# Matmuls over constants while TensorE waits, in a graph network with two mixtures of experts

## The edit

A function `warm(n)` waits until the next work bank is free and issues n matmuls of the constant `ones` by itself into it (512 columns each, from 128 columns read four times). It does not take the bank: the next user writes over it. Thirteen calls are put ahead of places where TensorE waits, 414 matmuls in all.

```diff
+            def warm(n):
+
+                k = w[0]
+                pe.wait_ge(work_drained, k - 2)
+                for _ in range(n):
+                    pe.matmul(bank_w(k)[:, :], ones[:, :],
+                              ones[:, :].unsqueeze(1).to_broadcast([128, KD, 128]), start=True, stop=True)
...
+            warm(24)
             pe.wait_ge(flags_ready, 1)
...
+            warm(18)
             transpose("T1", U, ln_out, NT * LN_OUT["x1"])
             pe.wait_ge(work_drained, WORK["LG"])
             logits("LG", 0, G0)
+            warm(8)
             transpose("T2", Z, z_done, 0)
...
             hidden(0, 6, 1, NT)
+            warm(8)
             pe.wait_ge(gates_ready, 1)
...
+            warm(14)
             hidden(0, 6, NT, 8)
...
             hidden(3, 11)
+            warm(6)
             pe.wait_ge(bt_in[0], 16)
...
             second(3, 13)
 
+            warm(90)
             transpose("T3", U, ln_out, NT * LN_OUT["x2"])
...
             conv(0, 14)
+            warm(48)
             transpose("T4", U, xs_src, NT)
             conv(1, 16)
 
+            warm(92)
             transpose("T5", Z, xs_src, 2 * NT)
             pe.wait_ge(work_drained, WORK["LR"])
             logits("LR", 36, NX)
+            warm(8)
             pe.wait_ge(work_drained, WORK["LRB"])
             logits_back("LRB", logT[0], NX)
+            warm(16)
             pe.wait_ge(sel_ready, 1)
...
             pe.wait_ge(acc_drained, ACC["END"])
+            warm(70)
             pe.wait_ge(items_ready, 1)
...
             gather(16)
+            warm(12)
             with pe.Fori(0, n_items) as i:
```

## What the kernel has to compute

```python
x = x + _L0_gnn_ref(_layernorm(x), W_rel, b_rel, W_self, b_self, src, dst, edge_type, node_type)
x = x + _L0_ffn_ref(_layernorm(x)[None], ...)[0]   # 4 groups x 8 experts, all computed, gated, a norm per group
x = x + _L1_gnn_ref(_layernorm(x), edge_index, ...) # two mean-aggregating convolutions with norms
x = x + _L1_ffn_ref(_layernorm(x)[None], ...)[0]    # top 2 of 8 experts, 512 -> 2048 -> 512, gelu
```

```python
h = layernorm(x); logits = h @ w_r.T + b_r
topk_vals, topk_idx = top_k(logits, 2); gates = softmax(topk_vals)
hid = gelu(h @ W1[e] + b1[e]); y = hid @ W2[e] + b2[e]
out = x + sum(gates * y[topk_idx])
```

## Where the time went without the edit

| What | Value |
|---|---|
| time, median of three runs | 1118.9 us |
| the profiled execution: time, span | 1121.38 us, 1119.5 us |
| TensorE matmul busy | 909.8 us (81%) |
| VectorE, ScalarE, GpSimd busy | 710.5, 444.7, 328.2 us |
| chain of waits: TensorE, VectorE, issue, GpSimd | 62%, 16%, 9%, 5% |
| mean granted TensorE clock | 0.886 of full speed |
| TensorE's idle before transposes (line 700), for U of line 1000 / Z of line 1029 / U of line 1451 | 37.2 (3 waits) / 23.5 / 12.9 us |
| TensorE's idle before line 918, for the gathered rows | 21.0 us |

### One profiled run, no edit

One profiled execution on the slowest core, in us unless ns is written; L12 is line 12 of the kernel. 1 busy time (PEld: TensorE's weight loads), 2 busy tenths in 40 slices (PEclk: granted clock), 3 DMA queues, 4 the chain that ended last, 5 costly groups with the idle time before them and its releaser, 6 DMA issues.

```text
span 1119.5 us, 16924 instructions
## 1 busy us (share of the span) xinstructions
PE 909.8 (81%) x5505; PEld 791.7 (71%) x5506; DVE 710.5 (63%) x1316; ACT 444.7 (40%) x753; POOL 328.2 (29%) x159
## 2 busy tenths in 40 slices
PE   3969897999778998739588160999999999999980
PEld 2747796888568885539377130998899999989970
DVE  7892587775687676893664870485375585555582
ACT  2221486543213431131120401475365675646660
POOL 4232200000001554220300145254254464443454
PEclk9989898999798997969899555699699999999995
DMA  7221200000495331120200016585466686656554
GB/s 233 72 76 38 76 0 1 1 1 1 170 364 156 102 99 57 37 95 1 94 1 1 0 44 212 194 275 197 154 204 244 208 286 217 225 187 219 181 181 138
DMA packets 48650, 141.02 MB, mean 126 GB/s; under 512 B 7769, under 2 KB 8150, under 8 KB 48350
## 3 DMA queue, kind: packets, MB, share of 16 engines
q1 hardware_dynamic: 38354, 125.17, 32.5%
q10 hardware_dynamic: 5772, 10.12, 2.7%
q0 software_dynamic: 4480, 5.14, 1.7%
HBM read 118.65 MB, written 21.75 MB: 125 GB/s over the span
## 4 chain that ended last, share of the span: by engine, by line
PE 62%; DVE 16%; issue 9%; POOL 5%; DMA 3%; ACT 2%; DVEq 1%; ACTq 0%; POOLq 0%; SPq 0%
PE bank L682 50%; PE bank L773 7%; DVE stats L980 2%; POOL BIG L395 2%; POOL wsp L395 2%; DVE HB L1391 1%; DVE Z L1025 1%; PE bank L700 1%; DVE BIG L973 1%; DMA U<-in_wmoe 1%; DVE HB L1128 1%; POOL BIG L428 1%; PE bank L902 1%; DMA BIG<-og_rows,slot 1%; PE bank L837 1%
## 5 line engine op out<-in xcount | busy, mean ns | idle before, releaser
L682 PE MATMUL bank<-BIG 128*128 128x512 f32 (+5 forms) x1443 | 247.6, 332 | 0.0
L682 PEld LDWEIGHTS bank<-BIG 128*128 128x128 f32 (+2 forms) x1443 | 218.8, 193 | 24.3
L391 POOL TENSOR_TENSOR wsp<-raw,wsp 128x1024 fp32r<-128x1024 f32 x36 | 90.7, 2537 | 443.9 <-ACT wsp L443 443.9
L395 POOL TENSOR_TENSOR wsp<-raw,wsp 128x1024 fp32r<-128x1024 f32 x40 | 96.5, 2415 | 216.7 <-ACT wsp L443 130.5
L682 PE MATMUL bank<-wsp,BIG 128*125 128x512 f32 (+1 forms) x612 | 156.2, 406 | 4.6 <-DVE BIG L973 3.4
L682 PEld LDWEIGHTS bank<-BIG,wsp 128*128 128x128 f32 x1080 | 142.7, 208 | 9.8 <-issue 7.8
L682 PE MATMUL bank<-BIG,wsp 128*128 128x256 f32 (+1 forms) x1080 | 142.9, 296 | 6.9 <-issue 6.9
L443 ACT ACTIVATE wsp<-raw 128x1024 fp32r<-128x1024 f32 x112 | 115.0, 1055 | 76.1 <-PE bank L682 73.9
L682 PEld LDWEIGHTS bank<-wsp,BIG 128*125 128x125 f32 (+1 forms) x612 | 115.1, 192 | 33.1 <-issue 5.3
L682 PE MATMUL bank<-wsp,XT 128*125 128x512 f32 x480 | 116.5, 405 | 5.0 <-issue 3.2
L682 PEld LDWEIGHTS bank<-wsp,XT 128*125 128x125 f32 x480 | 91.7, 192 | 29.3 <-issue 4.2
(11 more groups left out here) (208 smaller groups left out, 1078.7 us busy)
## 6 DMA issues: line engine op xcount, KB each, us to landing
raw<-in_wmoe SPq DMA_DIRECT2D x76, 512.0 KB, 4.5
HB<-in_wmoe SPq DMA_DIRECT2D x38, 512.0 KB, 4.5
U<-in_wmoe SPq DMA_DIRECT2D x38, 512.0 KB, 4.6
raw<-in_wstat SPq DMA_DIRECT2D x36, 512.0 KB, 3.5
xg_rows<-BIG SPq DMA_DIRECT2D x1, 6656.0 KB, 24.1
og_rows<-BIG SPq DMA_DIRECT2D x1, 6144.0 KB, 39.1
Z<-xg_rows SPq DMA_DIRECT2D x10, 512.0 KB, 4.5
BIG<-gate_rows ACTq DMA_DIRECT2D x32, 156.5 KB, 3.2
```

Source lines behind the costliest of these rows:

```text
L391: pool.tensor_tensor(low, raw[:, slot, :], hi.bitcast(F32), ALU.subtract).then_inc(weight_lo, 1)
L395: pool.tensor_tensor(split_slot(k, 1), raw_slot(k), split_slot(k, 0).bitcast(F32), ALU.subtract).then_inc((even_lo, odd_lo)[k % 2], 1)
L682: last = pe.matmul(o_, l, r, start=start and n == 0 and m == 0, stop=stop and n == len(terms) - 1 and m == 2)
```

## Measured

The kernel now needs 0.85% less time.

The changed kernel takes 1108.49 us (median of 18 runs, 1103.5 to 1113.11 us), the kernel before 1118.84 us (18 runs, 1113.29 to 1125.19 us). The ratio is 0.9915, with a 95% interval of 0.9895 to 0.9935: 10.35 us less. A ratio leaves out the slow runs, those more than 1.5% above the fastest run of their kernel: none of the change and of the kernel before, one of ten and two of ten in two of the experiments, while the medians and bounds of those experiments are of all ten.

A forecast was written before the change was run, and what follows sets the result against it. TensorE was taken to bound the kernel, with 62% of the span. Savings of 20 us, perhaps 3 us more from router logits and first hidden layer, less about 2 us of overruns, gave 1098 us, range 1080 to 1114 us.

The forecast's parts named there:

- likeliest case: Whole kernel: faster by over 1%, chance 0.68, against 0.23 for within 1% and 0.09 for slower by over 1%.
- the sum: Whole kernel: savings from faster matmuls after the filled waits, all on the chain, add up to 20 us.
- the slow item at 790.09 us: Expert loop: 15.62 us for 72 matmuls after a wait without a filler; no saving was counted for it.
- The largest term: First expert item: its first 72 matmuls take 15.61 us, the same 72 later 8.15 us; 7.5 us saved.
- The ten bias matmuls of the second layer: Bias matmuls at 427.60 us, 8.64 us long: 4.3 us saved if they run twice as fast.
- the twelve matmuls behind them: Twelve matmuls after the bias matmuls: 5.47 us against 2.93 us for the next twelve; about 2.5 us saved.
- The three long norms: Work after each of the three long norms: some 2 us saved each, an estimate, less than half of 4.72 us.
- The rival: Four long strings: clock already fallen, fillers at 0.46 us each overrun by about 55 us, about 1174 us; slower chance 0.09.

## Looking back

### Why the prediction was right in direction and wrong in its cause and size

The prediction was 1098 us, 20.8 us below the 1118.84 us measured before; 1108.49 us came, half of that saving. Its likeliest case, faster by over 1%, did not come (0.85%). The direction is right and the time lies in the range of 1080 to 1114 us, but by luck: the reason given for the saving does not hold.

The main cause of the gain is that the added instructions moved the expert loop within TensorE's program, so that its code is not loaded a second time. In the trace of before TensorE waits 2.50 us ahead of the third expert item (a pass of the loop), the last of three 16 KB loads of its code arrives in that wait, the granted clock falls to 0.50, and the item takes 46.16 us in place of 33.36 us. In both traces of the change these loads and the wait are absent; with 2.67 us of the second item, the idle at its end, that is 15.5 of the 17.8 us between the two spans. With the strings' 828 instructions kept and their work taken out the kernel took 1107.64 us; with their work kept and the loop put back at its old place within a load of code it took 1120.09 us, against 1118.76 us for the kernel before beside it. The kernel before with 60 small instructions put at its start and no string took 1116.33 us in one traced execution, with the wait and 27 loads, and 1105.48 us in another, with no wait and 23 loads. The work in the strings, which was the purpose of the change, is worth nothing that can be measured: with the loop at its old place a ratio of 1.0004, between 0.9968 and 1.0041. The Trainium skill says in "Runtime: NRT & Kernel Launch", section "Instruction fetch mechanics", that code comes in 16 KiB blocks of 256 instructions and that a taken branch whose target is not at hand has to wait for a load; the trace agrees, with 27 loads of 0.44 MB and four more for 1,024 more instructions.

- The step that failed first is the sum, which gave 20 us to strings that raise the clock, and which counted nothing for the slow item at 790.09 us because it had no filler. The saving lies in that item and in the wait ahead of it. Over seven stretches of TensorE's program, from the second layer to the end of the first expert item, the strings' work took off 0.7 us in one pair of traces and added 4.6 us in another.
- The largest term, 7.5 us for the first expert item (15.61 us for its first 72 matmuls against 8.15 us later), brought 0.28 us: they still take 15.33 us, and 15.62 us in the second trace of the change. The strings did bring the clock up, but 3.60 us of idle followed the last of them and the clock fell after that idle had ended. One load of code falls in the idle ahead of the first item in all eight traces (3.53 to 5.50 us of idle), so that what held the item up is probably its code, which a string ahead of the loop does not shorten; no run took that load away. The long string, and windows of TensorE around the start of the item at 697.85 us, with the change (bounds, length, matmul busy, granted clock, DMA share, GB/s):

```profile
671.69 18.95 PE L691 MATMUL bank<-ones 128*128 128x512 f32 x70 [0.83 <-issue]
```

```profile
688.00:691.00 3.00, 3.00 (x17) 1.00 0.52 153
691.00:694.00 3.00, 3.00 (x17) 1.00 0.88 343
694.00:697.00 3.00, 0.26 (x2) 1.00 0.87 318
697.00:700.00 3.00, 2.15 (x12) 0.70 1.03 419
700.00:704.00 4.00, 4.00 (x20) 0.50 0.60 238
704.00:708.00 4.00, 4.00 (x21) 0.50 0.02 4
708.00:712.00 4.00, 4.00 (x21) 0.50 0.53 161
712.00:716.00 4.00, 4.00 (x18) 0.59 0.63 232
716.00:720.00 4.00, 4.00 (x32) 1.00 0.28 87
```

  At 0.50 the clock is at its lower level, 1.2 GHz, in spite of 21.9 us of full-size constants before the gap (18.95 and 2.99), and it stays there until after 712 us while TensorE is busy without a break. The Trainium skill, "TensorE: Matmul & The Clock Gate", section "HAM oscillation — how this bites in real kernels", describes gaps between bursts that bring the lower clock back on; the trace agrees, with 3.60 us of gap and 15.33 us for the 72 matmuls.
- The ten bias matmuls of the second layer and the twelve matmuls behind them were to give 4.3 and 2.5 us; they gave -0.25 and 0.74 us. The string of six ahead of them could not run in the wait it was meant for: it waits for a free work bank, which is also what the bias matmuls wait for, so it began after 2.25 us of idle and then delayed them by 2.1 us (424.19 to 426.27). Nor did the ten bias matmuls, on 4 rows, bring the clock back: they kept TensorE busy for 8.89 us at 0.50, as the windows of that stretch say:

```profile
424.00:426.00 2.00, 1.81 (x6) 0.78 0.72 256
426.00:428.00 2.00, 2.00 (x3) 0.50 0.02 6
...
434.00:436.00 2.00, 2.00 (x4) 0.50 0.83 217
436.00:438.00 2.00, 2.00 (x6) 0.50 0.11 45
438.00:440.00 2.00, 2.00 (x9) 0.81 0.00 0
```

- The three long norms were to give 2 us each. After the string of 90 the twenty transposes take 4.02 us (2.58 + 1.44) in place of 4.72 us. After the string of 48 the slow stretch only came later, from the idle into the work: the second convolution's first 60 matmuls take 15.48 us, and 14.19 us where the strings had no work.
- The rival, strings at the lower clock that overrun by 55 us, did not come about: 90 took 20.58 us in a wait of 22 us. What cancelled the gains of the strings was not overruns of that size but delays and slow stretches of one or two microseconds each.

What stays open: which executions load the code again. The place of the loop seems to set how often. All 18 runs of the change take at most 1113.11 us; of ten with the strings at work and the loop at its old place two take 1110.14 and 1111.77 us and the others 1116.31 us and more; of ten of the kernel before moved by 60 instructions four take 1116.33 us and more. Only eight executions were traced, so that the other times are not tied to loads one by one. The kernel before moved by a whole load, 256 instructions, had the wait and the slow item in the one execution that was run. The loop of the kernel moved by 60 lies at the same place within a load as that of the change, and still loaded its code again in one trace of two, so that this place does not decide by itself. Why the place and the moment matter was not settled. The two traces of the change show that it can run without these loads, not that it always does.

### What to carry to other kernels

When instructions are added to an engine that runs a loop with large branches, time the same number of instructions without the work before crediting the work, and compare the instruction loads of the two traces: here their going accounts for 15.5 of the 17.8 us between the two traces. Of a string of fillers, ask whether it can run during the wait (here the one of six waited for the same bank as the work behind it) and whether the next real work follows it closely (here 3.60 us behind a string were followed by 15.33 us for 72 matmuls). A rise of the mean granted clock, here from 0.886 to 0.942, or of TensorE's busy time, here by 75 us, is no gain in itself.

### What the runs showed of the hardware that was not expected

A gap of 2.4 to 2.9 us in TensorE's stream at the third item cost 9.5 to 15.8 us in all, since the lower clock lasted on into busy work: 2.9 us of the second item and 6.5 us of the third in the cheapest trace, of the kernel before moved by 60 instructions (48.67 and 39.90 us against 45.73 and 33.36 us without the gap), 2.7 and 12.8 us in the trace of before. Whether the gap occurred differed from one execution of one program to the next (27 or 23 loads). All four traces with the gap have nine loads of code from 694 us on, and all four without it have four. And ten float32 matmuls on 4 rows held TensorE busy for 8.89 us with the clock at its lower level from the first to the last.
